# One staging buffer for the last three small tables, and a shorter lead of the one-hot builds

### Which function is being tuned?

```python
e = jnp.stack([tbl_f[ids[:, f]] for f in range(26)], axis=1)       # [2048, 26, 128]
sd = jnp.einsum('bfd,bd->bf', e, dense)                            # dense features with each vector
ss = jnp.einsum('bfd,bgd->bfg', e, e)                              # all pairs of vectors
z = jnp.concatenate([dense, sd, ss[:, iu, ju]], axis=1)            # iu, ju: upper triangle
h = jnp.concatenate([z, dense], axis=1)                            # 607 columns
h = jnp.maximum(h @ W_top1 + b_top1, 0.0)                          # 512
h = jnp.maximum(h @ W_top2 + b_top2, 0.0)                          # 256
y = h @ W_top3                                                     # 1
```

### What does the change do?

Tables 7 to 9 (numbers 6 to 8 in the code) get one buffer of their own, `staged`, which they use in turn. Table 6 is still loaded in the first slot and split early in the second; tables 7 and 8 are loaded and split later, for use in the third slot. ScalarE waits for six split tables instead of nine ahead of the second round. The buffers of one-hot units go from six to five; four units of the second round instead of seven are counted as built before the first dot products, and the lead of later builds goes from four to three. The picks are dealt out anew in the slots t = 1 to 3: 1 instead of 5 behind the dot products of t = 1, and the second round's end now comes before the dot products of t = 2, with none of the next round ahead of it (eight before).

```diff
--- before.py
+++ after.py
@@ -46,10 +46,10 @@
 STREAM = [(r, i, c) for r in range(ROUNDS_IN_ALL) for i in range(NP - EXTRA[r]) for c in range(PARTS_OF[i])]
 UNITS = [(r, i, h) for r in range(ROUNDS_IN_ALL) for i in range(NP - EXTRA[r]) for h in range(2)]
 UNIT_AT = {u: n for n, u in enumerate(UNITS)}
-UNIT_BUFFERS = 6
-
-
-FIRST_BUILT, SECOND_LEAD, LEAD = 7, 2, 4
+UNIT_BUFFERS = 5
+
+
+FIRST_BUILT, SECOND_LEAD, LEAD = 4, 2, 3
 STAGES = 3
 EVEN_ROWS = 112
 COUPLES = [(r, j) for r in range(ROUNDS_IN_ALL) for j in range((NP - EXTRA[r] + 1) // 2)]
@@ -61,7 +61,7 @@
 GAP_Z, GAP_A, GAP_B, GAP_C, GAP_D, GAP_E = range(6)
 GAPS = 6
 AHEAD = 8
-BEHIND_FIRST_GRAM, BEHIND_GRAM = 16, 5
+BEHIND = [16, 1] + [5] * (TILES_IN_ALL - 2)
 ROUND_END = [sum(1 for (q, _, _) in STREAM if q <= r) for r in range(ROUNDS_IN_ALL)]
 
 
@@ -72,17 +72,18 @@
         return ROUND_END[0]
     if r + 1 == ROUNDS_IN_ALL:
         return len(STREAM)
+    if t == 2:
+        return ROUND_END[r]
     return ROUND_END[r] + AHEAD + (t % 2) * (ROUND_END[r + 1] - ROUND_END[r]) // 2
 
 
 def shares_of(t):
 
-    behind = BEHIND_FIRST_GRAM if t == 0 else BEHIND_GRAM
     if t == 0:
-        return [16, 16, 16, 0, 0, behind]
-    n = picks_before_gram(t) - picks_before_gram(t - 1) - (BEHIND_FIRST_GRAM if t == 1 else BEHIND_GRAM)
+        return [16, 16, 16, 0, 0, BEHIND[t]]
+    n = picks_before_gram(t) - picks_before_gram(t - 1) - BEHIND[t - 1]
     n = max(n, 0)
-    return [0, n // 4, n // 4, n - n // 4 * 2 - n // 7, n // 7, behind]
+    return [0, n // 4, n // 4, n - n // 4 * 2 - n // 7, n // 7, BEHIND[t]]
 
 
 PICK_AT = [0]
@@ -230,8 +231,10 @@
         idb = [sb(f"idb{b}", [P, 2, WIDE], I32) for b in range(IDS_BUFFERS)]
         onehot = [sb(f"onehot{b}", [ROWS_PER_PART, PARTS // 2, WIDE], F32R) for b in range(UNIT_BUFFERS)]
         early = vecs[2][:, :, :].rearrange("p b v -> p (b v)")
-        stages = [early[0:ROWS_PER_PART, k * PARTS * P:(k + 1) * PARTS * P] for k in range(3)]
-        table = [stages[i % STAGES][:, 0:PARTS_OF[i] * P].rearrange("p (c d) -> p c d", d=P) for i in range(NP)]
+        table = [early[0:ROWS_PER_PART, (i % STAGES) * PARTS_OF[i] * P:(i % STAGES + 1) * PARTS_OF[i] * P].rearrange(
+            "p (c d) -> p c d", d=P) for i in range(SMALL_TABLES)]
+        staged = sb("staged", [ROWS_PER_PART, PARTS, P])
+        table += [staged[:, :, :] for i in range(SMALL_TABLES, NP)]
         parts = [sb(f"parts{i}", [ROWS_PER_PART, PARTS_OF[i], 2, P], F32R) for i in range(NP)]
 
         turned = [pb(f"turned{b}", [P, GROUP, P]) for b in range(2)]
@@ -334,9 +337,9 @@
 
             def load_table(i):
 
-                if i >= STAGES:
-
-                    sp.wait_ge(last_kept, i - STAGES + 1)
+                if i >= STAGES and i != SMALL_TABLES:
+
+                    sp.wait_ge(last_kept, i - STAGES + 1 if i < SMALL_TABLES else i)
                 src = tables[PICKED[i]].rearrange("(p c) d -> p c d", c=PARTS_OF[i])
 
                 sp.dma_start(table[i][0:EVEN_ROWS, :, :], src[0:EVEN_ROWS, :, :]).then_inc(table_landed[i], 16)
@@ -365,8 +368,6 @@
 
             sp.wait_ge(turned_full, 5)
             load_table(6)
-            load_table(7)
-            load_table(8)
             sp.dma_start(w1d2, w1_dense.rearrange("(a p) n -> p a n", a=2)).then_inc(w1d_landed, 16)
             sp.dma_start(w1p[:, :, :], w1_pairs.rearrange("(c p) n -> p c n", c=CHUNKS)).then_inc(w1p_landed, 16)
             sp.dma_start(w2s[:, :, :], w2.rearrange("(c p) n -> p c n", p=P)).then_inc(weights_landed, 16)
@@ -381,6 +382,8 @@
                 while asked < len(COUPLES) and units_through(asked - IDS_BUFFERS) <= built_before_gram(t):
                     load_ids(asked)
                     asked += 1
+                if t < 2:
+                    load_table(7 + t)
 
             sp.wait_ge(y_ready, TILES)
             sp.dma_start(out_v, y[:, :]).then_inc(stored, 16)
@@ -425,7 +428,7 @@
                 act.wait_ge(onehot_used, units_through(n))
                 if (r, j) == (1, 0):
 
-                    act.wait_ge(last_kept, NP)
+                    act.wait_ge(last_kept, SMALL_TABLES)
                 low = VECS - 1 - members[-1]
                 for s in range(2):
                     src = picked[n % 2][:, 0:len(members), s, :].rearrange("p v (j q) -> p j q v", j=4)
@@ -486,9 +489,7 @@
                 keep_ended(0, GAP_D)
                 keep_gram(act, nc.scalar.copy, 0, ACT_QUADRANTS, gram_kept_act)
                 split_first(6)
-                split_first(7)
                 pack(0)
-                split_first(8)
                 keep_held(0, GAP_E)
                 keep_pairs(0)
 
@@ -498,12 +499,16 @@
                 keep_ended(t, GAP_A)
                 keep_turned(t, 2)
                 keep_turned(t, 3)
+                if t == 2:
+                    split_first(8)
                 keep_ended(t, GAP_B, GAP_C)
                 for g in range(4, len(groups_of(t))):
                     keep_turned(t, g)
                 keep_ended(t, GAP_D)
                 keep_gram(act, nc.scalar.copy, t, ACT_QUADRANTS, gram_kept_act)
                 keep_held(t, GAP_A, GAP_B, GAP_C, GAP_D)
+                if t == 1:
+                    split_first(7)
                 pack(t)
                 if t == 1:
                     act.wait_ge(weights_landed, 16 * WEIGHT_DMAS)
@@ -613,21 +618,19 @@
                 build(u)
             keep_blocks(0)
             fold(0)
-            split_last(6)
-            build(built + 4)
-            build(built + 5)
-            split_last(7)
-            build(built + 6)
-            split_last(8)
-            dve.wait_ge(last_kept, NP)
             nc.vector.memset(vecs[2][:, :, VECS:SLOTS], 0.0).then_inc(zeroed, 1)
 
             for t in range(1, TILES):
+                for u in range(built_before_gram(t - 1), built_before_gram(t)):
+                    build(u)
+                    if t == 2 and u == built_before_gram(1) + 1:
+                        split_last(7)
+                    if t == 2 and u == built_before_gram(1) + 4:
+                        split_last(8)
                 if t == 1:
                     dve.wait_ge(w1d_landed, 16)
                     nc.vector.tensor_tensor(w1d[:, :], w1d2[:, 0, :], w1d2[:, 1, :], ALU.add).then_inc(w1d_summed, 1)
-                for u in range(built_before_gram(t - 1), built_before_gram(t)):
-                    build(u)
+                    split_last(6)
                 if t == 2:
                     dve.wait_ge(weights_landed, 16 * WEIGHT_DMAS)
                 if t == LAST:
```

### What does the profiler show before the change?

How to read it: one execution, slowest core, us unless ns; L and a number is a source line. 1 busy time by engine, 2 the same in 40 slices (tenths; PEclk the granted TensorE clock), 3 DMA queues, 4 the chain that set the end, 5 groups by cost and what they waited for, 6 DMA issues and landing times.

```text
span 377.2 us, 10506 instructions
## 1 busy us (share of the span) xinstructions
PE 340.8 (90%) x4218; PEld 327.0 (87%) x4218; DVE 293.6 (78%) x785; ACT 174.9 (46%) x442; POOL 266.0 (71%) x282
## 2 busy tenths in 40 slices
PE   0567849899999999999999999999999999999885
PEld 0557839899999999998999999999999999998874
DVE  2999795897969889696969879696978879673342
ACT  1263633534544463454535363464535354355453
POOL 5777777777777777777777777777777777777400
PEclk9998999999999999999999999999999999999999
DMA  7994995255233724256332634347332532222100
GB/s 135 221 242 122 262 282 103 59 89 110 71 85 61 120 73 82 70 97 102 77 81 65 111 79 85 72 88 112 78 82 60 116 77 72 57 60 55 37 2 1
DMA packets 24746, 36.32 MB, mean 96 GB/s; under 512 B 6614, under 2 KB 18518, under 8 KB 24698
## 3 DMA queue, kind: packets, MB, share of 16 engines
q1 hardware_dynamic: 15802, 17.42, 24.8%
q0 software_dynamic: 8896, 18.24, 19.8%
HBM read 35.62 MB, written 0.01 MB: 94 GB/s over the span
## 4 chain that ended last, share of the span: by engine, by line
PE 81%; issue 5%; POOL 4%; DVE 4%; ACT 3%; DMA 3%; DVEq 0%; ACTq 0%
PE picked L667 34%; PE gram L723 16%; PE pre L679 10%; PE turned L704 8%; PE small L690 7%; PE pre L676 4%; POOL rows L397 4%; DMA rows<-in_table,idx 2%; DVE onehot L572 2%; PE small L736 2%; ACT blocks L307 1%; DVE parts L559 1%; DMA idx<-in_ids 1%; ACT late L455 1%; ACT vecs L416 0%
## 5 line engine op out<-in xcount | busy, mean ns | idle before, releaser
L397 POOL DMA_INDIRECT rows<-in_table,idx x278 | 265.7, 956 | 87.4 <-issue 78.0
L667 PE MATMUL picked<-onehot,parts 125*128 125x256 f32 x1188 | 161.0, 291 | 17.6 <-DVE parts L559 16.1
L667 PEld LDWEIGHTS picked<-onehot,parts 125*128 125x128 f32 x1188 | 150.1, 196 | 18.7 <-issue 18.3
L572 DVE TENSOR_SCALAR onehot<-idb,rowid_small 125x256 fp32r<-125x256 int32 x384 | 121.0, 390 | 5.5 <-DMA idb<-in_picked_ids 5.5
L307 DVE COPY blocks<-gram 27x216 f32<-27x216 f32 x96 | 37.0, 385 | 52.6 <-PE gram L723 45.0
L307 ACT COPY blocks<-gram 27x216 f32<-27x216 f32 x160 | 52.7, 329 | 36.1 <-PE gram L723 29.5
L723 PE MATMUL gram<-vecs 128*59 128x54 f32 x2048 | 64.3, 219 | 4.8 <-ACT vecs L416 2.3
L723 PEld LDWEIGHTS gram<-vecs 128*59 128x59 f32 x2048 | 59.9, 134 | 9.6 <-ACT blocks L307 2.8
L416 ACT COPY vecs<-turned 128x512 f32<-128x512 f32 (+1 forms) x82 | 42.6, 571 | 50.9 <-PE turned L704 50.9
L572 DVE TENSOR_SCALAR onehot<-idb,rowid_large 125x256 fp32r<-125x256 int32 x210 | 65.6, 386 | 0.0
L679 PE MATMUL pre<-pairs,w1p 117*128 117x128 f32 x360 | 50.0, 275 | 0.4 <-issue 0.4
(11 more groups left out here) (46 smaller groups left out, 113.9 us busy)
## 6 DMA issues: line engine op xcount, KB each, us to landing
idb<-in_picked_ids SPq DMA_DIRECT2D x31, 256.0 KB
rows<-in_table,idx POOLq DMA_INDIRECT x278
vecs<-in_table SPq DMA_DIRECT2D x6, 448.0 KB
vecs<-in_table SPq DMA_DIRECT2D x3, 560.0 KB
dense_rows<-in_dense SPq DMA_DIRECT2D x16, 64.0 KB
idb<-in_picked_ids SPq DMA_DIRECT2D x7, 128.0 KB
w1p<-in_w_pairs SPq DMA_DIRECT2D x1, 702.0 KB
late<-in_w_dense SPq DMA_DIRECT2D x1, 512.0 KB, 11.5
```

Of the source, the lines that this page charges most:

```text
L397: pool.indirect_dma_start(rows[:, n % ROW_BUFFERS, :], None, tables[f], bass.IndirectOffsetOnAxis(ap=idx[:, t, f:f + 1], axis=0),).then_in ...
L572: last = nc.vector.tensor_scalar(onehot[u % UNIT_BUFFERS][:, c, :], idb[n % IDS_BUFFERS][0:ROWS_PER_PART, i % 2, :], rowid[i][:, at:at + 1 ...
L667: last = nc.tensor.matmul(dst, parts[i][:, c, a, :], onehot[u % UNIT_BUFFERS][:, c % half, :], start=(c == 0 and a == 0), stop=(c == PARTS ...
```

### What were the times without the change?

| | |
|---|---|
| time, median of 3 runs | 379.98 us (378.7 to 380.56) |
| profiled execution, its own time | 379.16 us |
| its span in the trace | 377.2 us |
| TensorE (PE) busy | 340.8 us, 90% |
| VectorE (DVE) busy | 293.6 us, 78% |
| GpSimd (POOL) busy with gather instructions | 266.0 us, 71% |
| ScalarE (ACT) busy | 174.9 us, 46% |
| PE's share of the chain that ended last | 81% |

### Did it help?

Change in run time: +0.78%.

The changed kernel takes 382.57 us, median of 15 runs (380.81 to 384.15), beside 379.77 us for the kernel before on the same chips: ratio 1.0078, 95% interval 1.0055 to 1.0100. It is about 3 us slower. The profiled executions differ by the same: spans of 380.1 and 377.2 us.

What follows compares the result with a forecast made beforehand. TensorE and GpSimd's gathers set the pace: 5.01 us wait less 1.01 us copy leaves about 4, gathers pass at most 2.7, the lead takes 1.2 to 1.8; likeliest gain 1.2 us, so 378.8 us, range 377.0 to 381.2.

Steps and rivals of the forecast that it cites:

- the bound on what the gathers let through: Last tile: the last gather's rows land near 352.4 us, TensorE turns them about 355.1; at most 2.7 us reaches the end.
- the surplus: TensorE's gain ahead of its rows; if lost to them early, in t = 2, only 1.2 us remains.
- The removed wait: Near 50 us: TensorE's 5.01 us wait for ScalarE, held by nine tables' splits, goes; about 4 us left after the copy.
- The gathers as a limit: GpSimd issues a gather every 1.25 us to the end; gathers do not move, so at most 2.7 us gets through.
- The copy behind the last picks: Before the dot products of t = 2: they now wait for a copy of the second round's last picks, 1.01 us.
- The lead: Builds after the fold are one unit closer to use: 0.2 to 0.3 us in six odd slots, 1.2 to 1.8 us.
- The other side that I named: One-hot column waits of 0.3 us in all thirteen slots, row waits eating the gain: about 382 us; slower by over 0.5%: 0.15.

### Why was the prediction wrong?

The forecast was 378.8 us, 1.2 us faster, within 377.0 to 381.2 us. It took 382.57 us, ratio 1.0078 to the kernel before. The cause has two parts. In the third slot (from the dot products of tile t = 1 to those of t = 2) TensorE, now early, ran into rows that GpSimd's gathers had not brought yet: the wait of 3.50 us, the low clock behind it and a new copy gave back the 4.3 us by which it was ahead, and 1.3 us more. And the builds' shorter lead cost about 2.2 us in the slots behind. The step that failed is the bound on what the gathers let through: I took it at the last tile, where it is 2.7 us, and counted on 1.2 us even if the surplus went early; in the third slot the gathers let nothing through.

**The removed wait: right in mechanism, its size met by luck.** TensorE's 5.0 us wait for ScalarE, held by the splits of nine tables, is gone, and the second tile's dot products start at 59.76 instead of 64.09 us, 4.3 us earlier, where I had about 4 us. But 2.0 us of that were there at t = 0, by a stretch of low clock (31.2 to 34.5 us) that the profile before happened to have and the one after not. The second slot itself gained 2.4 us, because new waits for rows (0.77 and 2.08 us) and a low clock behind them took the rest. In the profiles of three variants of the changed kernel with all its gathers (lead of four, ninth table not loaded, both) that slot took 20.5 to 21.5 us instead of 26.75, and it did not help them: the dot products of t = 3 start at 108.70 to 110.65 us there, 109.46 us in the changed kernel and 108.25 us in the kernel before.

**The gathers as a limit: right in kind, looked for in the wrong place.** I said that GpSimd's gathers do not move and let at most 2.7 us through, worked out at the last tile. At the last tile there was no wait for rows at all. The limit struck in the third slot, where TensorE waited 3.50 us for them. I had mentioned that slot in half a sentence and put no rows to it. Two numbers would have made the limit tighter there: rows landed 4.2 us after their gather's start (73.30 to 77.51 us) and not 2.2 us, which I had read from a quiet stretch at the end (the page after gives 2.5 us as the median over the run) while the DMA engines were 89% busy here; and this slot's fourth group is reached with five picks fewer done, so being early there is worth 1.25 us less than it looks. Before, that group was turned at about 80.05 us; at 77.51 us less five picks it is just 1.3 us ahead. Of that the low clock took 1.5 us and the copy 0.8 us, which leaves it 1.0 us behind, and 1.3 us were measured at t = 2. That the gathers do not move was right in result, 73.30 beside 73.47 us for the one waited for, but only because two things cancel: the 15 gathers up to it started 1.56 us earlier and took 1.4 us longer, with single ones of 1.90 and 1.56 us instead of 0.94 beside VectorE's splits, which the change had moved there. That the gathers' pace is what ate the gain is shown by taking six of the second tile's gathers out: the changed kernel gains 1.2% (ratio from 1.0078 to 0.9956), the kernel before nothing (1.0011). The Trainium skill ("DMA: Bandwidth & Descriptors", SWDGE vs HWDGE vs iDMA) says that gathers issued by GpSimd and transfers issued by SyncE sit in different queues of the same DMA engines, which take turns between them; the longer landing among SyncE's traffic is in line with that, but no run here isolates it. The obvious suspect, the ninth table's load of 0.64 MB in that stretch, is not needed for it: without it rows still took 4.9 us to be used, with the ids' load (256 KB) beside them.

**The price behind a wait: left out.** I counted waits by their length. Behind the 3.5 us wait TensorE's granted clock was 0.50 for about 3 us, and 38 matmuls took 6.29 instead of 4.76 us, 1.5 us more. The kernel before paid 1.6 us in the same way behind its 5.0 us wait, so taking that wait out was worth more than 5.0 us, had nothing come in its place. But the changed kernel paid it twice, behind its new wait of 2.08 us as well. A wait moved is not a wait cut by its length.

**The copy behind the last picks: right.** I put 1.0 us on the dot products of t = 2, which now wait for ScalarE's copy of the last picks; it is 0.83 us, and 0.15 us more in the middle, where the kernel before has 0.16 us too.

So the third slot's loss of 5.6 us is 3.5 (rows) + 1.5 (clock) + 0.8 (copy), less 0.6 for a wait of 1.41 us ahead of the pair transposes that became one of 0.81 us: 5.2 us. The rest, 0.4 us, is not put down to anything.

**The lead: right in mechanism, under-sized.** I expected 0.2 to 0.3 us in each of six odd slots. Five of them grew by 0.38, 0.36, 0.49, 0.33 and 0.54 us, and the sixth by 0.07: 2.2 us in all, where I had 1.2 to 1.8. From the units' times alone I had 0.21 us a slot and had added up to 0.1 us for the way from a build's end to its first use; measured, that way is 0.15 us or more. Setting the lead back to four with five buffers brought the five back to 21.33 or 21.34 us, and a lead of three in the kernel before, with six buffers, gave the same growth (21.72 to 21.85 us) and a ratio of 1.0032. Which also says that the lack of the sixth buffer by itself costs nothing in these slots.

**The sum.** I let the lead's loss come out of a surplus. By the end of the third slot there was none: the changed kernel was already 1.2 to 1.3 us behind, so the 2.2 us, less 0.4 us that the kernel before lost in one slot of its own (21.74 us), went straight to the end. The other side that I named, 382 us by row waits that eat the gain and a short lead, has the right time, in part by luck: its 0.3 us in all thirteen slots, 3.9 us, were 0.3 to 0.5 us in five, 2.1 us.

**What stays open.** How much the ninth table's load costs by itself: without it the ratio is 1.0033 (0.9996 to 1.0069), against 1.0078 (1.0055 to 1.0100) with it, and the row wait of that run was longer, 6.57 us. What holds the gathers' rows back in the third slot was not isolated: neither the ids' load, which the changed kernel issues at 75.16 us and the kernel before at 78.30 us, nor VectorE's splits beside the gathers were taken away in a run. And with rows out of the way the load, split and pick of the ninth table through the single staging buffer hold TensorE for 2.39 us there, so a kernel with more gathers in hand would have met this next.

### What carries over to other kernels?

A wait taken out early in this pipeline was worth only as much as the next resource's slack at the very next place where they meet, not at the end. So list for every stage when its inputs land under that stage's DMA traffic, and when they would be wanted after the change. When a staging buffer is paid for with a queue's depth, work out the new lead in the tightest repeated slot; a tenth or two of a microsecond there comes back as many times as the slot. Count a wait of TensorE together with the slow stretch behind it, and do not take it as won when it only moves.

### What did the hardware show that I had not expected?

- A gather's rows landed about 2.2 us after its start in the quiet end and 4.2 us in a stretch with a table and ids on the DMA engines; without the table, with ids alone (256 KB), it was still 4.9 us to their use.
- GpSimd left never more than 0.33 us between two gathers in the profiles of the kernel before, of the changed one and of the four runs that kept all gathers, though TensorE was up to 7 us earlier at t = 1. Nearly all gathers took 0.94 us, so one started every 1.25 us; every one of 1.5 us or more, up to 2.03 us, stood beside a split of a table by VectorE.
- TensorE's granted clock fell to 0.50 behind waits of 5.0 us (before), 2.1 and 3.5 us (after) and 2.4 us (six gathers fewer), and stayed there for some 3 us of full work each time; with the ninth table not loaded it fell during a wait of 6.6 us and stayed low for some 5 us of work behind it. With six gathers fewer, two of the twelve runs kept a mean granted clock of 1.00, and they were the two fastest, 375.07 and 375.44 us beside a median of 377.82 us.
